# Padding a mixture-of-experts row table in pairs of experts: 128 partitions and two regions per transfer

## The chip, the cores and the metric

The kernel runs on one core of a Trainium2 chip. The metric is the time of the program on the device, in microseconds (us), as the median of several runs. The engines are TensorE (matrix products), VectorE, ScalarE and GpSimd (elementwise work; GpSimd also issues indirect DMAs), and SyncE, which here issues nearly all other DMAs. 16 DMA engines move the data. Every engine runs its own list of instructions and waits on semaphores.

## The reference

One transformer layer on x of 8 sequences x 256 tokens x 256 features: causal attention with 16 heads of 16, then a mixture of 64 experts of which each token uses 8.

```python
def reference(x, wq, bq, ..., gate_w, w13, w2):
    x = x + attention(layernorm(x))            # 16 heads of 16, causal, softmax in fp32
    t = layernorm(x).reshape(-1, 256)          # 2048 tokens
    probs = softmax(t @ gate_w.T)              # 64 experts
    topk_w, topk_idx = top_k(probs, 8)
    combine = (one_hot(topk_idx, 64) * topk_w[..., None]).sum(axis=1)
    for e in range(64):                        # every expert, weight 0 where not chosen
        g, u = t @ w13[e][:128].T, t @ w13[e][128:].T
        out += combine[:, e:e+1] * ((silu(g) * u) @ w2[e].T)
    return x + out.reshape(x.shape)
```

## The kernel before

**Attention** goes batch by batch (8 batches, `NB`), and in a batch by pairs of heads (8 pairs, `PAIRS`; the program calls one pair of one batch a unit). The queries and keys of a batch, each split in a high and a low part, are written by SyncE to a DRAM tensor `parts` (`parts_out`) and read back in another layout as `q_stack` and `k_stack` (`stacks(b, half)`, one half for four pairs of heads). TensorE's first score product of a half waits for its stacks. The semaphore `s0_done` counts pairs of heads whose score products are done.

**Routing.** Two batches later in the same loop, VectorE finds the eight experts of each token and its place in each expert's region. GpSimd then scatters the token's row (256 features, 64 probabilities, 64 small indices; `RW` = 352 words, 1408 bytes) to the DRAM tensor `routed`, eight times per tile of 128 tokens. `routed` has one region of `REG` = 2176 rows per expert. The rows of an expert that are used by its products are the first `CAP` = 320; more are treated after the loop over experts.

**Padding.** Rows of a region that no token fills must hold zeros and an index that makes the send skip them. So before anything is scattered, all 64 regions get their first rows filled from a tile `pad_rows` in SBUF. VectorE fills that tile at the start; SyncE issues the transfers (`fill`), eight ahead of the first batch's parts, then two at each pair of heads until all 64 are out, which is at the fourth pair of the fourth batch. GpSimd waits for all of them (`prefill_done`) before its first scatter.

**Order on SyncE.** SyncE's list is written out by hand. At each pair of heads it waits for `s0_done`. After the fourth pair of a batch it first issues the next batch's parts and the first half of its stacks; after the eighth pair the second half; then the padding of that step. All its DMAs go through one queue.

**Experts.** Four experts' weights (`wexp`) and rows (`xt`, 320 rows) are in flight; each expert is two products and one back, with inputs split in two fp32r parts. GpSimd sends weighted results by indirect DMA to `pairs`, from where the eight results of a token are read and summed at the end.

Of the kernel before, what the change touches and what calls it, by code (L numbers as in the profile page):

```python
# [8 lines left out]
NE, TOPK, INTER = 64, 8, 128  # L9
P = 128  # L10
# [6 lines left out]
CAPT = 3  # L17
HALF_P = P // 2
CAP = 2 * P + HALF_P
FILL_P, FILL_T = 112, 3  # L20
REG = T + P
PRC = D
RW = D + NE + NE // 2
# [10 lines left out]
MAX_OVER = 115  # L34
STACK_DMAS = 16 * 6
HALF = PAIRS // 2
FIRST_FILLS, STEP_FILLS = 8, 2
EARLY = 6
VALUES_AT = 4
LOOP_B = (2, 6)  # L40
# [5 lines left out]
def program(nc, x, wq, wk, wv, wo, bqk, bv, bo, gate, experts, consts, y):  # L46
# [4 lines left out]
    routed = nc.dram_tensor("routed", [NE * REG, RW], fp32, kind="Internal").ap()  # L51
# [6 lines left out]
    with ctx:  # L58
        def sb(name, shape, dt=fp32):
            return ctx.enter_context(nc.sbuf_tensor(name, shape, dt))  # L60

        def sem(name):
            return ctx.enter_context(nc.semaphore(name))
# [20 lines left out]
        pad_rows = sb("pad_rows", [P, FILL_T, RW])  # L84
# [113 lines left out]
        prefill_done, ranks_ready = sem("prefill_done"), sem("ranks_ready")  # L198
# [26 lines left out]
        def carry_wait(eng):  # L225


            eng.sem_inc(s_held, 1)
# [46 lines left out]
        def unit(b, s):  # L275
            return b * PAIRS + s
# [7 lines left out]
        def _(sp):  # L284
# [9 lines left out]

            def fill(first, n):

                with sp.Fori(first, first + n) as e:
                    sp.dma_start(routed[bass.ds(e * REG, FILL_P * FILL_T), :].rearrange("(p t) d -> p (t d)", p=FILL_P),
                                 pad_rows[0:FILL_P, :, :].rearrange("p t d -> p (t d)")).then_inc(prefill_done, 16)

            def held(s, value):
                wait(sp, s, value)
# [3 lines left out]
            def parts_out(b):  # L306

                held( stacks_in[1], b * STACK_DMAS)
                for i in range(2):
                    held( qkl_ready[i], b + 1)  # L310
                    sp.dma_start(parts[i].rearrange("v c p t -> p v c t"),
                                 qkp[i][:, :, :].bitcast(fp32).rearrange("p v (c t) -> p v c t", c=DC)).then_inc(qk_out[i], 16)

            def stacks(b, half):

                held( s0_done, unit(b - 1, (half + 1) * PAIRS // 2))
                cols = slice(half * HALF, (half + 1) * HALF)

                held( qk_out[0], b * 16 + 16)
                if isinstance(b, int) and b == 0:  # L320
                    sp.wait_ge(s_empty, 1)
                for r in range(2):
                    rows = slice(r * P // 2, (r + 1) * P // 2)
                    for v in range(2):
                        sp.dma_start(qs[r * P // 2 + v:(r + 1) * P // 2:2, r, cols, :].bitcast(fp32)
                                     .rearrange("p s t -> p (s t)"),
                                     parts[0, v, half, rows, :].rearrange("(d s) t -> d (s t)", s=HALF)
                                     .unsqueeze(1).broadcast_to([HD, 2, HALF * SEQ])).then_inc(stacks_in[half], 16)
                held( qk_out[1], b * 16 + 16)
                for g in range(2):  # L330
                    sp.dma_start(ks[g:P:2, cols, :].bitcast(fp32).rearrange("p s t -> p (s t)"),
                                 parts[1, :, half].rearrange("v (d s) t -> d v (s t)", s=HALF)).then_inc(stacks_in[half], 16)

            fill(0, FIRST_FILLS)
            parts_out(0)
            stacks(0, 0)
            stacks(0, 1)
            filled, peeled = FIRST_FILLS, 0
            while filled < NE:
                for s in range(1, PAIRS + 1):  # L340
                    sp.wait_ge(s0_done, unit(peeled, s))
                    if s == PAIRS // 2:
                        parts_out(peeled + 1)
                        stacks(peeled + 1, 0)
                    if s == PAIRS:
                        stacks(peeled + 1, 1)
                    if filled < NE:
                        fill(filled, STEP_FILLS)
                        filled += STEP_FILLS
                peeled += 1  # L350
            with sp.Fori(peeled, NB - 1) as b:
                parts_out(b + 1)
# [42 lines left out]
            with sp.If(total > 0):  # L395
                with sp.Fori(0, total) as t:
                    row = sp.value_load(over_table[bass.ds(t, 1), 0:1], min_val=0, max_val=NE * REG - P)
                    e = sp.value_load(over_table[bass.ds(t, 1), 1:2], min_val=0, max_val=NE - 1)
# [33 lines left out]
        @block.gpsimd  # L432
        def _(pool):
            pool.memset(qs[:, :, :, :].bitcast(fp32).rearrange("p r s t -> p (r s t)"), 0.0).then_inc(s_empty, 1)
            for i, (part, whole) in enumerate(zip(split, raw)):
                pool.wait_ge(ws_rounded, i + 1)
                pool.tensor_tensor(part[1][:, :, :], whole[:, :, :], part[0][:, :, :].bitcast(fp32), ALU.subtract)\
                    .then_inc(ws_split, 1)
            pool.wait_ge(bias_ready, 1)
            pool.wait_ge(s_x0, 16)  # L440
            pool.wait_ge(s_xrest, 16)
            for b in range(NB):
                pool.tensor_tensor(xb[:, b * QT:b * QT + QT, :], xall[:, b * QT:b * QT + QT, :],
                                   bos[:, :].unsqueeze(1).broadcast_to([P, QT, D]), ALU.add).then_inc(xb_ready, 1)
            pool.wait_ge(prefill_done, 16 * NE)

            def routable(b):
                pool.wait_ge(rowx_ready, b + 1)
                pool.wait_ge(probs_ready, b + 1)
                pool.wait_ge(slots_ready, b + 1)  # L450

            def scatter(b, ks):
                for k in ks:
                    for t in range(b * QT, (b + 1) * QT):
                        pool.indirect_dma_start(  # L455
                            out=routed, out_offset=bass.IndirectOffsetOnAxis(ap=slots[:, t, k:k + 1], axis=0),
                            in_=rows[:, t, :], in_offset=None).then_inc(scattered[k], 16)

            def send(q, k):
                pool.wait_ge(oa_out, q * 4 + k + 1)  # L460
                carry_wait(pool)
                for j in range(2):
                    pool.indirect_dma_start(  # L463
                        out=pairs, out_offset=bass.IndirectOffsetOnAxis(ap=tok[k][:, j:j + 1], axis=0),
                        in_=osb[k][:, j, :], in_offset=None, bounds_check=T * TOPK - 1,
                        oob_is_err=False).then_inc(sent[k], 16)
                if k % 2 == 1:
                    pool.wait_ge(ob_out, q * 4 + k + 1)
                    carry_wait(pool)
                    pool.indirect_dma_start(  # L470
                        out=pairs, out_offset=bass.IndirectOffsetOnAxis(ap=tok_two[k // 2][:, 0:1], axis=0),
                        in_=osb_two[k // 2][:, :], in_offset=None, bounds_check=T * TOPK - 1,
                        oob_is_err=False).then_inc(sent_two[k // 2], 16)


            order = list(reversed(range(TOPK)))
            for b in range(NB - 2):
                routable(b)
                scatter(b, order)
            routable(NB - 2)  # L480
            scatter(NB - 2, order[:EARLY])
            routable(NB - 1)
            scatter(NB - 1, order[:EARLY])
            for i, k in enumerate(order[EARLY:]):
                for b in range(NB - 2, NB):
                    scatter(b, [k])
                if i > 0:
                    send(0, i - 1)
            for k in range(TOPK - EARLY - 1, 4):
                send(0, k)  # L490
            with pool.Fori(1, NE // 4) as q:
                for k in range(4):
                    send(q, k)
            pool.wait_ge(ov_stored, 16)
            total = pool.value_load(over_table[0:1, 3:4], min_val=0, max_val=MAX_OVER)
            with pool.If(total > 0):
                with pool.Fori(0, total) as t:
                    pool.wait_ge(v_osb, t + 1)
                    carry_wait(pool)
                    pool.indirect_dma_start(  # L500
                        out=pairs, out_offset=bass.IndirectOffsetOnAxis(ap=tok[0][:, 0:1], axis=0),
                        in_=osb[0][:, 0, :], in_offset=None, bounds_check=T * TOPK - 1,
                        oob_is_err=False).then_inc(v_sent, 16)
# [783 lines left out]
```

## Time and profile before

| | |
|---|---|
| median of 3 runs | 652.46 us (649.91 to 656.49) |
| profiled execution | 651.79 us, span 649.9 us |
| granted TensorE clock, mean | 0.863 of full |
| busy, share of the span | TensorE 72%, VectorE 72%, ScalarE 58%, GpSimd 50% |
| DMA | 173.00 MB, mean 266 GB/s |

No engine is busy all the time: the attention stage (to about 305 us), the stage of experts (to about 590 us) and the final sum have different limits. An average over the span therefore says little about a change in one stage; the timelines and windows of that stage do.

### The profile page before, as it was taken

To read this page: it belongs to the slowest core of one execution; us is meant where nothing else is said; L and a number is where in the kernel's file an instruction comes from. 1 tells how busy PE (TensorE), PEld (TensorE's weight loads), DVE (VectorE), ACT (ScalarE), POOL (GpSimd) and SP (SyncE) were. 2 spreads that over 40 slices of the span, in tenths; PEclk is the share of its full clock that TensorE was granted. 3 is DMA by queue.
4 is the path that set the end of the run, shared out by engine and by line. 5 is a ranking of instruction groups with operands and counts; after the bars stand their busy time and mean duration, and the time that the engine had idled before them with its cause. 6 is when DMAs were issued, how large, how long until landed. Compare 5 with 4: busy or idle time off the path is not lost.

```text
span 649.9 us, 13669 instructions
## 1 busy us (share of the span) xinstructions
PE 465.5 (72%) x3577; PEld 425.3 (65%) x3577; DVE 468.1 (72%) x1334; ACT 379.6 (58%) x1159; POOL 328.1 (50%) x305
## 2 busy tenths in 40 slices
PE   1487969687788798864086999999999989971000
PEld 1476858575677676752076999899989989960000
DVE  4345667657488877675675889899888879852777
ACT  2256758656577787661075777787777768730000
POOL 4230000000377777757777677877777667871000
PEclk9867889879698998897579999999999989985555
DMA  8878889889775767554498989999998879935995
GB/s 271 303 249 284 292 264 313 281 290 328 236 259 212 263 220 268 196 174 169 172 299 258 284 282 294 293 300 296 303 301 277 283 244 296 289 130 216 374 369 215
DMA packets 70978, 173.00 MB, mean 266 GB/s; under 512 B 12917, under 2 KB 30741, under 8 KB 68896
## 3 DMA queue, kind: packets, MB, share of 16 engines
q1 hardware_dynamic: 55024, 132.73, 63.1%
q0 software_dynamic: 15920, 39.88, 16.1%
q8 instruction: 14, 0.23, 0.2%
q14 instruction: 20, 0.16, 0.1%
HBM read 91.75 MB, written 85.12 MB: 272 GB/s over the span
## 4 chain that ended last, share of the span: by engine, by line
issue 18%; POOL 15%; DMA 11%; DVE 8%; PE 6%; ACT 3%; POOLq 1%; DVEq 1%; SPq 0%; ACTq 0%
POOL pairs L463 10%; DMA pairs<-osb_two,tok_two 5%; DMA rows<-pairs 4%; POOL routed L455 3%; DMA xall<-pairs 2%; ACT pr L818 2%; POOL pairs L470 1%; PE bank L700 1%; PE bank L550 1%; DVE nm L1028 1%; DVE xlo L1169 1%; PE bank L594 1%; DVE rows L1232 1%; DVE osb_two L1207 1%; ACT osb L901 0%
## 5 line engine op out<-in xcount | busy, mean ns | idle before, releaser
L455 POOL DMA_INDIRECT routed<-rows,slots x128 | 127.3, 994 | 177.8 <-DMA routed<-pad_rows 134.5
L463 POOL DMA_INDIRECT pairs<-osb,tok x128 | 146.6, 1146 | 50.1 <-issue 40.7
L818 ACT ACTIVATE pr<-bank,nm 128x256 f32<-128x256 f32 (+1 forms) x256 | 104.1, 418 | 79.1 <-DVE nm L1028 76.6
L1028 DVE TENSOR_REDUCE nm<-bank 128x2 f32<-128x512 f32 x64 | 44.1, 690 | 64.9 <-PE bank L569 64.1
L700 PE MATMUL bank<-xhi,whi 128*128 128x320 f32 x256 | 85.6, 334 | 0.0
L700 PE MATMUL bank<-xlo,whi 128*128 128x320 f32 x256 | 80.1, 313 | 0.0
L700 PE MATMUL bank<-xhi,wlo 128*128 128x320 f32 x256 | 80.1, 313 | 0.0
L710 PE MATMUL bank<-cst,xt 128*128 128x128 f32 x384 | 55.5, 282 | 31.8 <-DMA xt<-routed 17.9
L710 PEld LDWEIGHTS bank<-cst,xt 128*128 128x128 f32 x384 | 43.4, 145 | 37.9 <-issue 19.2
L1169 DVE TENSOR_TENSOR xlo<-bank,xhi 128x320 fp32r<-128x320 f32 x128 | 56.5, 480 | 7.9 <-ACT xhi L872 6.7
L1174 DVE TENSOR_TENSOR wlo<-wexp,whi 128x768 fp32r<-128x768 f32 x64 | 60.6, 948 | 0.2 <-ACT whi L877 0.2
L895 ACT CAST hhi<-hT 128x320 fp32r<-128x320 f32 x64 | 29.4, 460 | 53.3 <-DVE hT L1188 53.3
L872 ACT CAST xhi<-bank 128x320 fp32r<-128x320 f32 x128 | 48.4, 435 | 17.8 <-PE bank L710 17.6
L700 PE MATMUL bank<-whi,hhi 128*128 128x256 f32 x192 | 54.6, 284 | 0.6 <-DVE hlo L1192 0.6
L700 PE MATMUL bank<-whi,hlo 128*128 128x256 f32 x192 | 54.5, 284 | 0.0
L700 PE MATMUL bank<-wlo,hhi 128*128 128x256 f32 x192 | 54.3, 283 | 0.0
L901 ACT ACTIVATE osb<-bank,wgt 128x256 f32<-128x256 f32 x128 | 53.4, 468 | 0.9 <-PE bank L700 0.9
L877 ACT CAST whi<-wexp 128x768 fp32r<-128x768 f32 x64 | 53.8, 842 | 0.0
L567 PE MATMUL bank<-k_stack,q_stack 128*128 128x128 f32 x128 | 29.5, 317 | 33.1 <-ACT pr L818 32.0
L579 PE MATMUL bank<-cst,pr 128*128 128x128 f32 x256 | 52.0, 299 | 0.8 <-ACT pr L818 0.6
L818 ACT ACTIVATION_READ_ACCUMULATOR pr<-bank,nm 128x1 f32 x256 | 51.7, 202 | 0.0
L563 PE MATMUL bank<-k_stack,q_stack 128*128 128x256 f32 x128 | 33.5, 346 | 23.7 <-DMA k_stack<-parts 23.7
(172 smaller groups left out, 1294.9 us busy)
## 6 DMA issues: line engine op xcount, KB each, us to landing
routed<-pad_rows SPq DMA_DIRECT2D x64, 462.0 KB, 5.5
wexp<-experts_dram SPq DMA_DIRECT2D x65, 384.0 KB, 3.5
xt<-routed SPq DMA_DIRECT2D x64, 352.0 KB, 3.5
q_stack<-parts SPq DMA_DIRECT2D x64, 128.0 KB
k_stack<-parts SPq DMA_DIRECT2D x32, 256.0 KB
xall<-pairs SPq DMA_DIRECT2D x8, 1024.0 KB, 7.0
rows<-pairs SPq DMA_DIRECT2D x8, 1024.0 KB, 7.3
xt<-routed SPq DMA_DIRECT2D x64, 88.0 KB, 4.1
```

The source lines that it names most:

```text
L455: pool.indirect_dma_start(out=routed, out_offset=bass.IndirectOffsetOnAxis(ap=slots[:, t, k:k + 1], axis=0), in_=rows[:, t, :], in_offset= ...
L463: pool.indirect_dma_start(out=pairs, out_offset=bass.IndirectOffsetOnAxis(ap=tok[k][:, j:j + 1], axis=0), in_=osb[k][:, j, :], in_offset=N ...
L579: pe.transpose(ps_t[h][:, (1 + kt) * P:(2 + kt) * P], pr1[s % 2][:, h, kt * P:(kt + 1) * P], ident)
L700: last = pe.matmul(dst, a, b, start=(c == i == j == 0), stop=(c == chunks - 1 and i == 1))
L710: last = pe.transpose(ps_tx[c][:, tile_cols(k, j)], xt[k][:, j, c * P:(c + 1) * P], ident)
L818: last = act.activation(dst[s % 2][:, h, :], src[:, h * n:(h + 1) * n], ACT.Exp, bias=nm[:, s % 2, maxima + h:maxima + h + 1], scale=1.0, ...
L872: act.copy(xhi[k % 2][:, c, :], ps_tx[c][:, used(k)]).then_inc(xh_ready[c], 1)
L877: act.copy(whi[k][:, :], wexp[k][:, :]).then_inc(wh_ready, 1)
L901: last = act.activation(osb[kk][:, j, :], ps_oa[kk % 2][:, j * D:(j + 1) * D], ACT.Copy, scale=wgt[kk][:, j:j + 1])
L1028: dve.reduce_max(nm[:, s % 2, 0:2], ps_s1[s % 2][:, :].rearrange("p (h k) -> p h k", h=2), axis=AX.X, negate=True).then_inc(nm1_ready, 1)
L1169: dve.tensor_tensor(xlo[k % 2][:, c, :], ps_tx[c][:, used(k)], xhi[k % 2][:, c, :].bitcast(fp32), ALU.subtract).then_inc(xl_ready[c], 1)
L1174: dve.tensor_tensor(wlo[k][:, :], wexp[k][:, :], whi[k][:, :].bitcast(fp32), ALU.subtract).then_inc(wl_ready, 1)
```

## The change

`fill` writes the first `CAP` = 320 rows of two experts' regions in one transfer. The source is the whole tile, 128 partitions with five rows each (before: 112 partitions with three rows, 336 rows for one expert). The destination runs over 64 groups of five rows, then over the two experts. There are 32 transfers for 64. Four pairs go ahead of the first batch's parts, two more right behind the first batch's stacks, and then one pair at each pair of heads until all are out, which is at the second pair of the fourth batch.

```diff
-FILL_P, FILL_T = 112, 3
+FILL_T = 2 * CAP // P
...
-FIRST_FILLS, STEP_FILLS = 8, 2
+FIRST_FILLS, MORE_FILLS = 4, 2
...
             def fill(first, n):
-                with sp.Fori(first, first + n) as e:
-                    sp.dma_start(routed[bass.ds(e * REG, FILL_P * FILL_T), :].rearrange("(p t) d -> p (t d)", p=FILL_P),
-                                 pad_rows[0:FILL_P, :, :].rearrange("p t d -> p (t d)")).then_inc(prefill_done, 16)
+                regions = routed.rearrange("(e r) d -> e r d", r=REG)
+                with sp.Fori(first, first + n) as pair:
+                    two = regions[bass.ds(pair * 2, 2), 0:CAP, :]
+                    sp.dma_start(two.rearrange("e (a t) d -> a e (t d)", t=FILL_T),
+                                 pad_rows[:, :, :].rearrange("p t d -> p (t d)")).then_inc(prefill_done, 16)
...
             stacks(0, 0)
             stacks(0, 1)
-            filled, peeled = FIRST_FILLS, 0
-            while filled < NE:
+            fill(FIRST_FILLS, MORE_FILLS)
+            filled, peeled = FIRST_FILLS + MORE_FILLS, 0
+            while filled < NE // 2:
                 for s in range(1, PAIRS + 1):
                     sp.wait_ge(s0_done, unit(peeled, s))
...
-                    if filled < NE:
-                        fill(filled, STEP_FILLS)
-                        filled += STEP_FILLS
+                    if filled < NE // 2:
+                        fill(filled, 1)
+                        filled += 1
...
-            pool.wait_ge(prefill_done, 16 * NE)
+            pool.wait_ge(prefill_done, 16 * (NE // 2))
```

The change moves DMAs on SyncE's list. Its rows name the tile written and the tile read; a row with a branch closes a small loop, so one DMA row can run several times. First, the start of attention, before the change: behind the first batch's stacks (L325, L331) stands the padding of the first pair of heads, a loop of two.

```order
L311 DMA parts<-q_parts 128x4x256
L311 DMA parts<-k_parts 128x4x256
L325 DMA q_stack<-parts 32x1x1024 x4
L331 DMA k_stack<-parts 64x1x1024 x2
L325 DMA q_stack<-parts 32x1x1024 x4
L331 DMA k_stack<-parts 64x1x1024 x2
L297 UNCONDITIONAL_BRANCH
L297 ISA
L298 DMA routed<-pad_rows 112x1056
L297 REGISTER_ALU
L297 COMPARE_AND_BRANCH
```

The same place after the change, again on SyncE: a loop of two pairs of experts comes first, and the padding of the first pair of heads (one transfer) follows it.

```order
L327 DMA q_stack<-parts 32x1x1024 x4
L333 DMA k_stack<-parts 64x1x1024 x2
L298 UNCONDITIONAL_BRANCH
L298 ISA
L300 DMA routed<-pad_rows 64x2x1760
L298 REGISTER_ALU
L298 COMPARE_AND_BRANCH
L298 UNCONDITIONAL_BRANCH
L300 DMA routed<-pad_rows 64x2x1760
L298 REGISTER_ALU
L298 COMPARE_AND_BRANCH
```

Four experts more are thus padded ahead of the second batch's parts. Second, the end of the padding in the fourth batch, on SyncE before the change: the padding of the third pair of heads, the parts and half of the stacks of the fifth batch, the last padding, the other half.

```order
L298 DMA routed<-pad_rows 112x1056
L297 REGISTER_ALU
L297 COMPARE_AND_BRANCH
L311 DMA parts<-q_parts 128x4x256
L311 DMA parts<-k_parts 128x4x256
L325 DMA q_stack<-parts 32x1x1024 x4
L331 DMA k_stack<-parts 64x1x1024 x2
L297 UNCONDITIONAL_BRANCH
L297 ISA
L298 DMA routed<-pad_rows 112x1056
L297 REGISTER_ALU
L297 COMPARE_AND_BRANCH
```

And after it:

```order
L300 DMA routed<-pad_rows 64x2x1760
L298 REGISTER_ALU
L298 COMPARE_AND_BRANCH
L313 DMA parts<-q_parts 128x4x256
L313 DMA parts<-k_parts 128x4x256
L327 DMA q_stack<-parts 32x1x1024 x4
L333 DMA k_stack<-parts 64x1x1024 x2
L327 DMA q_stack<-parts 32x1x1024 x4
L333 DMA k_stack<-parts 64x1x1024 x2
```

The last padding now stands ahead of the fifth batch's parts, at the second pair of heads, and nothing stands between the two halves of the stacks.

## Rows read from the trace of the kernel before

**Rows 1.** The chain of waits: start us, us, what.
```profile
312.29 0.96 POOL routed L455
...
343.43 0.93 POOL pairs L463
```
**Rows 2.** Timeline of GpSimd: start us, us, instruction, idle time before it and its releaser.
```profile
172.63 1.12 POOL L455 DMA_INDIRECT routed<-rows,slots  x1 [134.54 <-DMA routed<-pad_rows]
...
279.95 0.96 POOL L455 DMA_INDIRECT routed<-rows,slots  x1 [4.13 <-issue]
...
300.91 0.96 POOL L455 DMA_INDIRECT routed<-rows,slots  x1 [0.99 <-issue]
```
**Rows 3.** Timeline of VectorE ahead of 279.95 us.
```profile
278.77 0.41 DVE L1107 TENSOR_SCALAR rows<-rank_in,cst 128x64 int16<-128x64 f32 x2
```
**Rows 4.** Waits: who, for whom, us in total, times, longest.
```profile
PE bank L563 <- DMA k_stack<-parts: 23.7, 5, 8.6
```
**Rows 5.** Timeline of TensorE: first (L563) and last (L571) score products.
```profile
95.95 0.79 PE L563 MATMUL bank<-k_stack,q_stack 128*128 128x256 f32 x2 [3.46 <-DMA k_stack<-parts]
...
124.31 0.42 PE L571 MATMUL bank<-causal_b,ident_b 128*128 128x256 bf16 x1
...
132.35 0.79 PE L563 MATMUL bank<-k_stack,q_stack 128*128 128x256 f32 x2 [5.52 <-DMA k_stack<-parts]
...
146.06 0.27 PE L571 MATMUL bank<-causal_b,ident_b 128*128 128x256 bf16 x1
...
162.32 0.42 PE L571 MATMUL bank<-causal_b,ident_b 128*128 128x256 bf16 x1
...
169.20 0.79 PE L563 MATMUL bank<-k_stack,q_stack 128*128 128x256 f32 x2 [4.32 <-DMA k_stack<-parts]
...
197.95 0.27 PE L571 MATMUL bank<-causal_b,ident_b 128*128 128x256 bf16 x1
...
227.61 0.27 PE L571 MATMUL bank<-causal_b,ident_b 128*128 128x256 bf16 x1
```
**Rows 6.** Timeline of SyncE's issues.
```profile
47.78 0.40 SPq L311 DMA_DIRECT2D parts<-q_parts  x1
...
146.20 9.89 SPq L298 DMA_DIRECT2D routed<-pad_rows  x8
156.35 1.75 SPq L311 DMA_DIRECT2D parts<-q_parts  x1
```
**Rows 7.** The tile of the padding: durations in ns, min/median/max, first and last start.
```profile
L298 SPq DMA_DIRECT2D routed<-pad_rows x64: 316/912/2771, 6.5 to 167.2; - x64
L917 DVE MEMSET pad_rows<- x1: 858/858/858, 1.0 to 1.0; 128x960 f32 x1
```
**Rows 8.** Windows: length, busy us of each engine, granted clock, DMA share, GB/s.
```profile
14.00:24.00 10.00, 8.32 (x37) 8.03 (x38) 2.28 (x4) 2.92 (x6) 2.27 (x2) 1.00 1.03 399
37.00:43.00 6.00, 4.79 (x21) 4.33 (x22) 2.74 (x6) 3.04 (x14) 1.09 (x1) 0.50 0.90 287
43.00:46.00 3.00, 3.00 (x21) 2.94 (x21) 1.42 (x4) 2.16 (x6) 0.00 (x0) 0.71 0.28 94
76.00:85.00 9.00, 8.73 (x82) 7.62 (x86) 6.67 (x17) 7.44 (x30) 0.00 (x0) 1.00 0.99 334
112.00:121.00 9.00, 7.65 (x79) 6.26 (x80) 7.56 (x32) 5.84 (x26) 0.00 (x0) 1.00 0.98 325
122.00:124.00 2.00, 0.41 (x2) 0.41 (x2) 1.71 (x7) 1.91 (x9) 0.00 (x0) 0.82 1.01 344
133.00:142.00 9.00, 8.99 (x82) 7.93 (x82) 6.03 (x20) 5.77 (x21) 0.00 (x0) 0.78 0.95 315
149.00:157.00 8.00, 6.24 (x70) 5.25 (x70) 5.71 (x18) 4.31 (x18) 0.00 (x0) 1.00 0.99 343
...
606.00:614.00 8.00, 0.00 (x0) 0.00 (x0) 5.51 (x10) 0.00 (x0) 0.00 (x0) 0.50 0.99 378
```
**Rows 9.** TensorE's first instruction.
```profile
11.67 1.09 PE L515 MATMUL bank<-cst,xn 128*128 128x128 f32 x4 [11.67 <-DMA bos<-bo_dram]
```

## The prediction

> **What bounds the kernel now.** I read the chain of waits first, backwards from the end [rows 1]. From 312.29 to 343.43 us it is GpSimd alone: the last scatters of routed rows, then the first send of an expert's result. GpSimd's timeline says what these hang on [rows 2]. It waits 134.54 us for the padding and starts to scatter at 172.63, one scatter each 1.27 us (0.96 and a gap of 0.30). By 275.8 it has caught up with attention: it sits 4.13 us and goes on at 279.95, just after VectorE has written the indices of that batch (278.77) [rows 3]; it waits for a batch once more ahead of 300.91. So attention sets when the last rows are scattered. An earlier end of the padding, alone, only makes the gap of 4.13 longer, and GpSimd could start 3.8 us later for nothing.
>
> So the padding matters only if it slows attention. TensorE's waits say that it does [rows 4]: 23.7 us in five waits are for the stacks of keys and queries, the longest, 8.6, at the very first score. Three others stand at the first score product of a batch [rows 5]: 3.46 us at 95.95 (third batch), 5.52 at 132.35 (fourth), 4.32 at 169.20 (fifth), 13.3 in all. After the padding has ended there is none. The last score products of the batches [rows 5] give lengths of 38.0 us (fourth, 124.31 to 162.32), 35.6 (fifth), and then 29.7 (sixth, 197.95 to 227.61).
>
> SyncE's timeline shows the cause [rows 6]. Padding is issued in blocks of eight transfers, which take 9.89 us, although one can be issued in 316 ns [rows 7]: SyncE is held by the transfers ahead. TensorE is through the fourth pair of heads of the fourth batch at 146.06 [rows 5], but the parts that this releases go out only at 156.35 [rows 6]. And the windows say what holds it [rows 8]: while padding is written the DMA engines are busy 0.95 to 0.99 of the time. From the second batch to the start of the fifth they bound attention, not TensorE.
>
> **The change, part by part.** The account is of the time that the DMA engines need for everything ahead of the fifth batch's stacks, the last that are late; what the first eight experts cost is apart.
>
> Bytes and rate. Before, one transfer carries 112 x 4224 = 473,088 bytes. After, one carries 128 x 7040 = 901,120 bytes for two experts, where two old ones carry 946,176: 5% less. The old rate is the mean of four windows full of padding [rows 8], (334 + 325 + 315 + 343) / 4 = 329 GB/s: 1.44 us each. The new rate is shown nowhere, and is the term that counts. Slow end: the same 329 GB/s, 2.74 us a pair. Fast end: what the same padding reached in 14 to 24 us, before the loop over heads, 399 GB/s at a share of 1.03 [rows 8], so 387, and 2.33 us a pair; loads in pieces of 8 KB come close (378). Between them lies the one other transfer to DRAM in the same queue and stage, the parts. They come from all 128 partitions and reach 344 GB/s with pieces of only 1 KB [rows 8], more than the padding with pieces of 4 KB from 112 partitions. That speaks for a gain from all partitions and longer pieces but proves no 387. I take the middle, 2.5 us a pair (360 GB/s).
>
> Amount. The old queue has 27 steps of two transfers there: 54 x 1.44 = 77.8 us. The new one has two pairs right behind the first stacks and 26 single ones: 28 x 2.5 = 70.0 us, and with these all the padding is out, while the old order leaves two transfers for later. Difference 7.8 us (slow end 76.7, so 1.1; fast end 65.2, so 12.6).
>
> The move. The two early pairs go where the DMA engines have room: they are busy 0.90 in 37 to 43 us and 0.28 in 43 to 46 [rows 8], so 0.6 + 2.2 = 2.8 us are idle. That much of the new work is hidden. What it costs: five pairs, 12.5 us, stand ahead of the second batch's parts and, begun a little before 37, end near 49; these parts go out at 47.78 [rows 6], and what they feed is needed only when the second batch starts, four pairs of heads later. If that cover were gone, the surplus of about 1 us would be paid; I put it at nothing.
>
> Together the fifth batch's stacks come 7.8 + 2.8 = 10.6 us sooner (slow 3.9, fast 15.4). That can't be worth more than the 13.3 us of waits that are there.
>
> The start. Eight old transfers at 399 GB/s take 9.5 us, four new ones 9.0. The first parts queue behind them, so the first score comes perhaps 0.3 us sooner (0 to 0.6). SyncE saves 32 issues, all hidden, since it is held by the transfers ahead. VectorE's first fill of the source tile grows from 960 to 1600 elements (858 ns [rows 7], then 1430) and the second in proportion, some 0.7 us in all, ahead of the first norm; but TensorE's first work waits to 11.67 for a load and not for VectorE [rows 9]. Hidden; without the cover 0.7.
>
> What the earlier end sets off. The last padding goes out near 150 instead of 167, so GpSimd starts to scatter about 15 us earlier, beside the parts and stacks of the fifth batch and no longer after them. A scatter moves 128 x 1408 = 180,000 bytes each 1.27 us [rows 2], 142 GB/s, 36% of 399. The parts and half of the stacks are 2.1 MB, 6.2 us at 340 GB/s; beside scatters all the way they would take 9.7. A loss of 0 to 3.5; GpSimd waits for the last landing first, and the stacks are partly limited by their own issue, so I take 1.
>
> GpSimd's start moves by more than attention does, and all that follows hangs on its last scatters, so the saving goes through to the end: 10.6 + 0.3 - 1 = 9.9 us. The profiled execution took 651.79 us (span 649.9), 0.67 under the median of the runs. 651.79 - 9.9 = 641.9; on the median of 652.46, 642.6.
>
> **The rivals.**
> A. The padding gets an undisturbed rate. If 112 partitions load the paths unevenly, full use gives 8/7 of 329, 376 GB/s, 2.40 us a pair, and 77.8 - 67.2 + 2.8 = 13.4 us; the cap of 13.3 then decides. 13.3 + 0.3 - 1 = 12.6: 639.9, and down to 636 if TensorE, without its breaks, is granted its full clock more often (0.78 of full in 133 to 142, 1.00 in 112 to 121 [rows 8], so partly at 1.2 instead of 2.4 GHz). Against it: 399 GB/s were reached from 112 partitions too, so these are not the whole cause. The Trainium skill (SBUF — State Buffer, "Door 1: The DMA port swizzle") has this as a rule: DMA reaches partitions through 16 ports of eight partitions each, so 112 leave some ports half used; by it the old padding could not pass 7/8 of the page's 436 GB/s, an estimate of 381, and the trace's 399 does not agree.
> B. The rate stays at 329. For it: same tile, queue and stage. Then 3.9 + 0.3 - 1 = 3.2: 649.3.
> C. As B, and the scatters beside the fifth batch's stacks cost all of 3.5, a new wait for part of the old one: 651.8, no difference. Also here: the stacks are late for another cause than padding. Against that, only padding stands ahead of the parts that go out 10.3 us late.
> D. Slower. What took the padding from 399 to 329 GB/s inside the loop isn't known. It may act more on longer pieces, or on writes that go to two regions 3 MB apart by turns. It decides from 77.8 + 2.8 = 80.6 us for 28 pairs, which is 2.88 us a pair or 313 GB/s. If the same factor, 0.82, strikes once more: 271 GB/s, 3.33 us a pair, 93.1 us, so 12.5 later, and with 1 - 0.3 for the rest 665.7. Against it: pieces of 8 KB reach 378 GB/s.
>
> **How the numbers follow.** Forecast (345 to 375 GB/s; 640 to 646): 0.43. A: 0.22. B: 0.20. C: 0.08. D: 0.07. A measurement of this kernel tells about 1%, 6.5 us, from no change. Below 645.9 lie A, nearly all of the forecast and a little of B: 0.66. Above 659 lies D: 0.07. The rest is 0.27. The range goes from A's low end, 635.5, to just short of C, 651.5; D, most of C and a small tail below stay out.
>
> **What would show each step.** GB/s in windows full of padding: 345 or more (forecast), about 329 (B), under 313 (D). TensorE's waits at the third, fourth and fifth batch: 13.3 us shrink to some 3. The fifth batch's parts go out near 146 instead of 156.35. The DMA engines are busy in 43 to 46 us. GpSimd's wait for the padding ends near 156, and its gap at the sixth batch grows to some 10 us. From the last score product to the end it takes as long as before; if that differs by over 2 us, the last step is wrong. The forecast as a whole is wrong if the waits for stacks stay although the padding is faster.

## The result and the profile after

The changed kernel takes 633.16 us (median of 4 runs, 629.0 to 637.34) against 654.44 for the kernel before in the same comparison (4 runs). The ratio is 0.969, with a 95% interval of 0.964 to 0.974: faster by about 3%. The forecast was 642.6 with a range of 635.5 to 651.5, so the time lies outside the range, on the side of the larger gain. The direction was right; the amount is about double. The profiled execution took 632.01 us, its span 630.2, 19.7 less than before.

The windows full of padding come first, since the rate was the open term. They answer to [rows 8]; the columns are as there.

```profile
14.00:24.00 10.00, 9.07 (x40) 8.37 (x39) 2.48 (x8) 3.50 (x7) 1.19 (x1) 1.00 1.00 407
37.00:43.00 6.00, 5.32 (x26) 4.86 (x25) 2.74 (x6) 2.92 (x11) 0.03 (x1) 0.50 1.01 421
43.00:46.00 3.00, 3.00 (x25) 3.00 (x24) 2.08 (x4) 2.75 (x12) 0.00 (x0) 0.87 0.85 343
70.00:76.00 6.00, 5.78 (x48) 5.44 (x47) 3.85 (x8) 5.09 (x17) 0.00 (x0) 1.00 1.02 424
118.00:124.00 6.00, 4.79 (x40) 4.12 (x38) 4.67 (x17) 5.52 (x21) 0.00 (x0) 1.00 1.01 421
131.00:136.00 5.00, 4.30 (x29) 3.58 (x27) 3.45 (x12) 4.78 (x20) 0.00 (x0) 1.00 1.01 422
```

In the loop over heads the padding now runs at 421 to 424 GB/s in these windows, where it ran at 315 to 343. A pair of experts takes 901,120 bytes / 422 GB/s = 2.14 us, against 2.88 for the two old transfers.

TensorE's waits for the stacks, in the list of waits of the kernel after (answers to [rows 4]); L566 is the old L563.

```profile
PE bank L566 <- DMA k_stack<-parts: 8.1, 1, 8.1
```

Only the very first is left. The three waits of 3.46, 5.52 and 4.32 us at the third to fifth batch [rows 5] are gone altogether. So is the fifth wait of [rows 4], which stood inside the fourth batch, at its second half of the stacks. Its row in TensorE's timeline of the kernel before:

```profile
150.66 0.50 PE L563 MATMUL bank<-k_stack,q_stack 128*128 128x256 f32 x2 [1.84 <-DMA k_stack<-parts]
```

A pair of heads ends its score products with line L574, the old L571. TensorE's timeline of the kernel after shows that line for the last pair of the third to sixth batch (117.42, 146.98, 176.51, 206.00) and for the first pair of the fourth and fifth (120.52, 150.12):

```profile
117.42 0.27 PE L574 MATMUL bank<-causal_b,ident_b 128*128 128x256 bf16 x1
...
120.52 0.27 PE L574 MATMUL bank<-causal_b,ident_b 128*128 128x256 bf16 x1
...
146.98 0.42 PE L574 MATMUL bank<-causal_b,ident_b 128*128 128x256 bf16 x1
...
150.12 0.27 PE L574 MATMUL bank<-causal_b,ident_b 128*128 128x256 bf16 x1
...
176.51 0.27 PE L574 MATMUL bank<-causal_b,ident_b 128*128 128x256 bf16 x1
...
206.00 0.27 PE L574 MATMUL bank<-causal_b,ident_b 128*128 128x256 bf16 x1
```

The fourth, fifth and sixth batch now take 29.6, 29.5 and 29.5 us, where the fourth and fifth took 38.0 and 35.6. SyncE shows why. In its timeline the parts for the fifth batch go out at 132.22 (before: 156.35 [rows 6]), and nothing holds their issue (0.37 us instead of 1.75). The score products of the fourth pair of heads, which release them, begin their last row at 131.86, so the parts leave as soon as they may:

```profile
126.65 3.13 SPq L300 DMA_DIRECT2D routed<-pad_rows  x3
132.22 0.37 SPq L313 DMA_DIRECT2D parts<-q_parts  x1
```

GpSimd's timeline, answering to [rows 2]:

```profile
138.30 1.12 POOL L458 DMA_INDIRECT routed<-rows,slots  x1 [101.28 <-DMA routed<-pad_rows]
...
229.57 0.96 POOL L458 DMA_INDIRECT routed<-rows,slots  x1 [9.22 <-DVE rows L1110]
...
258.26 0.95 POOL L458 DMA_INDIRECT routed<-rows,slots  x1 [8.76 <-DVE rows L1110]
```

It starts 34 us earlier, and then waits twice, for the rows of the fifth and of the sixth batch. The sixth batch's scatters start at 258.26 instead of 279.95. That is 21.7 us. The last score product is 21.7 earlier too, which shows in the row of that line over the whole span, first and last start (before: 34.8 to 285.3):

```profile
L574 PE MATMUL bank<-causal_b,ident_b x64: 272/273/421, 33.4 to 263.6; 128*128 128x256 bf16 x64
```

From there to the end of the span it is 366.6 us, against 364.6 before; two of the 21.7 us are given back in the stage of experts of this one execution. The other kernels below have 362 to 368 us there, so these two are within what that stretch does by itself.

### The profile page after: what moved, and what is told of

The parts are those of the page before. It is cut to its first block, busy times and chain, and to the rows that moved or that the text cites. A ratio compares the mean times of both kernels' runs of the same rounds, so it can differ in the third digit from the quotient of the medians.

```text
span 630.2 us, 13457 instructions
## 1 busy us (share of the span) xinstructions
PE 453.1 (72%) x3577; PEld 415.2 (66%) x3577; DVE 467.1 (74%) x1334; ACT 379.1 (60%) x1159; POOL 332.4 (53%) x305
## 4 chain that ended last, share of the span: by engine, by line
issue 19%; POOL 15%; DMA 13%; DVE 9%; PE 5%; ACT 3%; POOLq 1%; DVEq 1%; SPq 0%; ACTq 0%
POOL pairs L466 9%; DMA pairs<-osb_two,tok_two 6%; POOL routed L458 4%; DMA rows<-pairs 4%; DMA xall<-pairs 2%; ACT pr L821 2%; POOL pairs L473 2%; PE bank L553 1%; DVE xlo L1172 1%; PE bank L703 1%; DVE nm L1031 1%; DVE osb_two L1210 1%; DVE rows L1235 1%; ACT osb L904 1%; DVE hT L1191 0%
## 5 line engine op out<-in xcount | busy, mean ns | idle before, releaser
L458 POOL DMA_INDIRECT routed<-rows,slots x128 | 125.5, 980 | 158.0 <-DMA routed<-pad_rows 101.3
L466 POOL DMA_INDIRECT pairs<-osb,tok x128 | 152.4, 1191 | 48.0 <-issue 41.2
L898 ACT CAST hhi<-hT 128x320 fp32r<-128x320 f32 x64 | 29.5, 460 | 57.2 <-DVE hT L1191 56.9
L570 PE MATMUL bank<-k_stack,q_stack 128*128 128x128 f32 x128 | 29.0, 311 | 36.4 <-ACT pr L821 34.8
L570 PEld LDWEIGHTS bank<-k_stack,q_stack 128*128 128x128 f32 x128 | 21.1, 206 | 46.7 <-ACT pr L821 45.6
L582 PE MATMUL bank<-cst,pr 128*128 128x128 f32 x256 | 49.9, 291 | 0.8 <-ACT pr L821 0.6
```

The lines of the kernel that those rows point to most:

```text
L458: pool.indirect_dma_start(out=routed, out_offset=bass.IndirectOffsetOnAxis(ap=slots[:, t, k:k + 1], axis=0), in_=rows[:, t, :], in_offset= ...
L466: pool.indirect_dma_start(out=pairs, out_offset=bass.IndirectOffsetOnAxis(ap=tok[k][:, j:j + 1], axis=0), in_=osb[k][:, j, :], in_offset=N ...
L570: pe.matmul(ps_s0[:, h * P:(h + 1) * P], qs[:, h, s, 0:P], ks[:, s, 0:P], start=(h == 0), stop=False)
L582: pe.transpose(ps_t[h][:, (1 + kt) * P:(2 + kt) * P], pr1[s % 2][:, h, kt * P:(kt + 1) * P], ident)
```

## The experiments

Nine kernels. "Fifth batch" is the start of the last score product (L571) of that batch's first pair of heads, in the profiled execution; there the account of DMA time ends. The rate is that of windows full of padding inside the loop over heads. Each ratio is to the kernel before in the same comparison, where its median was 653.4 to 655.0 us.

| kernel | source of one transfer, piece | rate, GB/s | fifth batch at, us | median, us | ratio to before, 95% interval |
|---|---|---|---|---|---|
| before | first 112 partitions, 4224 B | 329 | 170.3 | 653.4 | 1 |
| after | all 128, 7040 B | 422 | 150.1 | 633.2 | 0.969 (0.964 to 0.974) |
| e1 | as after | 419 | 151.9 | 633.1 | 0.970 (0.961 to 0.979) |
| e2 | as before | 319 to 324 | 171.4 | 654.9 | 1.004 (1.000 to 1.009) |
| e3 | all 128, 4224 B | 416 | 160.3 | 644.7 | 0.989 (0.985 to 0.993) |
| e4 | first 64, 7040 B | 209 to 212 | 208.4 | 692.3 | 1.062 (1.047 to 1.076) |
| e5 | first 80, 5632 B | 290 | 182.4 | 666.8 | 1.020 (1.013 to 1.028) |
| e7 | as after, 40% more bytes | 415 | 176.2 | 657.2 | 1.004 (1.000 to 1.009) |
| e8 | every second, 64 in all, 7040 B | 399 to 406 | 152.1 | 636.1 | 0.972 (0.965 to 0.979) |

e6 and e9 put all padding first and are read by their windows.

### e1: the new transfers in the old order

```diff
--- the kernel after
-FIRST_FILLS, MORE_FILLS = 4, 2
+FIRST_FILLS, MORE_FILLS = 4, 0
...
-            fill(FIRST_FILLS, MORE_FILLS)
```

> The new transfers (128 partitions, two experts, 7040-byte pieces), but issued in the old order: four pairs ahead of the first parts, none behind the first stacks, one at each pair of heads, so 28 steps. If the rate of the transfers carries the gain and the early pairs only fill an idle spot of 2.8 us: time near 634 to 638, windows full of padding at about 420 GB/s, batches of 29 to 30 us. Rival, the move carries it: the time comes back to 645 or more.

Measured: 633.05 us, just under the expected 634 to 638, and the windows as expected. The early pairs are worth nothing that the medians can show (633.05 and 633.16 us, ratios 0.970 and 0.969, the first known to about 1%). In this kernel the DMA engines are busy only 0.55 of the time in 37 to 43 us and 0.36 in 43 to 46, and no wait for stacks at the third to fifth batch comes back. Its profiled execution has the last score product at 267.1, 3.5 us later than the changed kernel's; whether the order or the execution makes that difference was not separated.

```profile
43.00:46.00 3.00, 3.00 (x23) 2.94 (x23) 2.09 (x4) 2.75 (x12) 0.00 (x0) 0.81 0.36 150
58.00:64.00 6.00, 2.69 (x22) 2.27 (x21) 3.74 (x12) 4.18 (x18) 0.00 (x0) 1.00 1.01 419
```

### e2: the move alone

```diff
--- the kernel before
+            fill(FIRST_FILLS, 4)
-            filled, peeled = FIRST_FILLS, 0
+            filled, peeled = FIRST_FILLS + 4, 0
```

> The old transfers (112 partitions, one expert, 4224-byte pieces) in the new order: eight experts first, four more right behind the first stacks, then two at each pair of heads, 26 steps. By the account of DMA time this gives back the 2.8 us of idle time and two transfers less (2.9 us) ahead of the fifth batch's parts: 5 to 6 us faster than before, about 648, with 329 GB/s in windows full of padding and waits for stacks left at the third to fifth batch. Rival, the move is worth little: 652 to 654.

Measured: 654.88 us, a ratio of 1.004 (1.000 to 1.009). My expectation had counted wrongly. Ahead of the fifth batch's parts this order has 4 + 52 = 56 old transfers against 54, so two more, not fewer: +2.9 us, less the 2.8 of idle time. The account of the prediction itself gives nothing, as was measured, and it gives the third batch 4 x 1.44 - 2.8 = 3.0 us later: TensorE waits 8.10 us there, up to 98.74, where it waited 3.46, up to 95.95 [rows 5].

```profile
98.74 0.79 PE L564 MATMUL bank<-k_stack,q_stack 128*128 128x256 f32 x2 [8.10 <-DMA k_stack<-parts]
```

### e3 and e4: all partitions with short pieces, half of them with long ones

```diff
--- the kernel before
-FILL_P, FILL_T = 112, 3
+FILL_P, FILL_T = 128, 3        # e3
+FILL_P, FILL_T = 64, 5         # e4
```

> The kernel before with padding from 128 partitions instead of 112, three rows each, so 384 rows of one region and 14% more bytes; still one expert and 4224-byte pieces per transfer. Theory P (the loss came from using 112 partitions): windows full of padding at 390 to 410 GB/s, 541 KB in 1.36 us against 1.44, so 4 us of 54 transfers less and a time 3 to 8 us under before. Theory L (pieces of 4 KB lose time inside the loop over heads, longer ones don't): the rate stays near 330, 1.64 us a transfer, 11 us more ahead of the fifth batch, a time 8 to 12 us over before.

> The kernel before with padding from 64 partitions, five rows each: 320 rows of one region, 7040-byte pieces, 5% fewer bytes than before, the order of before. Theory L (the length of the pieces is what matters): above 400 GB/s, 1.1 us a transfer, and a time near that of the changed kernel, 633 to 638. Theory P (all 128 partitions are needed): 330 GB/s or less, 1.37 us or more, a time from 648 up to well over before; if half the partitions halve the rate, about 200 GB/s and 700 us or more.

Measured: 644.72 and 692.31 us. Theory P holds in both, theory L in neither, though both sizes lie a little beside it: e3 is 8.7 us faster than the kernel before, where 3 to 8 were expected, and e4 stays under the 700 expected for half the rate. e3 writes 14% more bytes with pieces as short as before and is 1.1% faster. Windows with padding and next to nothing else in them, of e3, then of e4:

```profile
58.00:64.00 6.00, 4.24 (x26) 3.85 (x24) 4.17 (x15) 3.32 (x15) 0.00 (x0) 0.78 1.03 416
```

```profile
70.00:76.00 6.00, 5.79 (x54) 5.12 (x58) 3.48 (x8) 4.61 (x19) 0.00 (x0) 0.73 0.99 209
118.00:124.00 6.00, 5.98 (x72) 4.97 (x70) 4.82 (x17) 4.08 (x14) 0.00 (x0) 1.00 0.99 212
```

The length of the pieces is a small part: 422 GB/s with 7040 bytes against 416 with 4224. Half the partitions, the first 64, have half the rate while the DMA engines show busy 0.99. So the share of busy time did not tell that the old padding ran below what the engines can do.

### e5: 80 partitions

```diff
--- the kernel before
-FILL_P, FILL_T = 112, 3
+FILL_P, FILL_T = 80, 4
```

> The kernel before with padding from 80 partitions, four rows each: 320 rows of one region, 5632-byte pieces. If the rate goes with the share of partitions that the source covers (64 gave about 220 GB/s in the loop, 128 gave 420), 80 give at most 275 GB/s: 450,560 bytes in 1.64 us or more, at least 54 x 0.2 = 11 us more DMA time ahead of the fifth batch than before, 662 to 675 us. Rival: only a source that fills 128 partitions is fast and any other loses a fifth: about 330 GB/s, 1.37 us, 648 to 653.

Measured: 666.82 us. The rate, 290 GB/s, is over the expected bound of 275, and far from 330:

```profile
118.00:124.00 6.00, 4.51 (x40) 4.12 (x40) 3.71 (x12) 3.31 (x14) 0.00 (x0) 1.00 0.99 290
```

So the rate is not in proportion to the number of partitions: 80 of 128 would give 263 GB/s of the 421 that all of them have, and 112 would give 368, where the kernel before has 329.

### e8: every second partition

The runs so far don't tell whether it is the number of partitions that counts or which ones. e8 takes 64 again, spread over all 128.

```diff
--- the kernel before
-FILL_P, FILL_T = 112, 3
+FILL_P, FILL_T = 64, 5
...
-                                 pad_rows[0:FILL_P, :, :].rearrange("p t d -> p (t d)")).then_inc(prefill_done, 16)
+                                 pad_rows[0:P:2, :, :].rearrange("p t d -> p (t d)")).then_inc(prefill_done, 16)
```

> The kernel with padding from 64 partitions and 7040-byte pieces, but from every second partition of the 128 instead of the first 64. If what counts is how many partitions (or that there are all 128), it is as slow as the first 64: 215 to 240 GB/s in the loop, about 690 us. If what counts is which paths the partitions share, and the first 64 share half of them while every second one touches all: well above 300 GB/s, up to 420, and 633 to 655 us.

Measured: 636.11 us, 56 us under e4, from the same number of partitions, pieces and bytes and in the same order of issue. Windows of e8:

```profile
70.00:76.00 6.00, 5.78 (x49) 5.47 (x49) 3.56 (x7) 5.09 (x17) 0.00 (x0) 1.00 0.99 406
88.00:94.00 6.00, 5.95 (x39) 5.56 (x39) 4.17 (x10) 4.48 (x18) 0.00 (x0) 0.75 0.97 403
133.00:142.00 9.00, 8.20 (x66) 7.10 (x66) 7.03 (x22) 7.44 (x31) 0.00 (x0) 1.00 0.98 399
```

So it is which partitions the source touches. With 64 transfers, one expert each, and the old order, e8 has a ratio of 0.972, against 0.969 for the whole change.

The Trainium skill has this rule (SBUF — State Buffer, "Door 1: The DMA port swizzle"): DMA reaches the partitions through 16 ports, partitions 0 to 63 lie on the eight even ones, and 64 to 127 on the odd ones, so a tile on the first 64 has half the bandwidth. That page of the Trainium skill gives about 218 GB/s for them; this case has 209 to 212, and agrees. By the port table of that page of the Trainium skill every second partition touches all 16, and e8's 399 to 406 GB/s agree too. The estimate that the prediction drew from the same page of the Trainium skill for 112 partitions, 381 GB/s, is not what the loop shows: its 315 to 343 lie below it.

### e6 and e9: all padding first, from 112 and from 128 partitions

```diff
--- the kernel before
-FIRST_FILLS, STEP_FILLS = 8, 2
+FIRST_FILLS, STEP_FILLS = 64, 2
...
-            while filled < NE:
+            while peeled < 4:
...
-FILL_P, FILL_T = 112, 3        # e9 only
+FILL_P, FILL_T = 128, 3        # e9 only
```

> The kernel before with all 64 old transfers ahead of the first parts, so that they run for some 80 us while the other engines have next to nothing to do. It asks why the old padding had 399 GB/s at 14 to 24 us and 329 in the loop. Theory 1, the work of the other engines slows it: 390 to 400 GB/s throughout, the last one out near 85 us. Theory 2, the 16 DMA engines fall out of step with each other and then meet at the same partitions: the rate falls to some 330 GB/s after a while although the engines idle, the last one out near 95 us. Either way the time is far longer, about 700 us.

> All 64 transfers ahead of the first parts again, now from 128 partitions, three rows each (384 rows of a region). The old ones, from 112, fell from 399 to about 320 GB/s there within 20 us, with the other engines idle. If falling out of step costs only where DMA engines must share the way to partitions, and 128 partitions give each its own, the rate stays at 410 to 420 GB/s to the end: 34.6 MB in about 83 us from 14 us on, the last one issued near 92. Rival, any long run of padding falls to 320 GB/s after 20 us: the last one issued near 112.

Measured: 709.64 and 710.98 us, one execution each. In e6 the rate falls, as theory 2 had it, and by more: SyncE is through with the padding at 101 us, not near 95. In e9 it is through at 86, where 92 was expected and 112 by the rival. Windows of 10 us of e6; after 44 us nothing but padding runs:

```profile
14.00:24.00 10.00, 8.58 (x40) 7.83 (x39) 2.61 (x9) 3.51 (x7) 1.04 (x1) 1.00 1.03 399
24.00:34.00 10.00, 0.00 (x0) 0.00 (x0) 2.61 (x13) 0.00 (x0) 6.96 (x6) 0.58 1.00 356
34.00:44.00 10.00, 0.00 (x0) 0.00 (x0) 0.00 (x0) 0.00 (x0) 2.83 (x3) 0.50 0.97 317
...
74.00:84.00 10.00, 0.00 (x0) 0.00 (x0) 0.00 (x0) 0.00 (x0) 0.00 (x0) 0.50 0.97 319
```

e9, the same windows:

```profile
14.00:24.00 10.00, 8.21 (x39) 7.46 (x37) 2.86 (x10) 3.50 (x7) 0.75 (x1) 1.00 1.03 413
...
34.00:44.00 10.00, 0.00 (x0) 0.00 (x0) 0.00 (x0) 0.00 (x0) 2.54 (x3) 0.50 1.03 415
...
74.00:84.00 10.00, 0.00 (x0) 0.00 (x0) 0.00 (x0) 0.00 (x0) 0.00 (x0) 0.50 1.02 414
```

The rate from 112 partitions falls from 399 to 317 GB/s and is 319 with every other engine idle, so the work of the other engines is not the cause. From 128 it stays. The first 10 us of padding in the kernel before showed a rate that it can't keep. That the 16 DMA engines run free of each other at first and meet on the way to the same partitions once they have drifted apart fits the fall but was not seen itself: the windows do not tell the engines apart.

e6 shows one thing more: how long a batch takes when no padding runs beside attention. The last score products of its third to fifth batch in TensorE's timeline:

```profile
198.41 0.27 PE L571 MATMUL bank<-causal_b,ident_b 128*128 128x256 bf16 x1
...
227.92 0.42 PE L571 MATMUL bank<-causal_b,ident_b 128*128 128x256 bf16 x1
...
257.38 0.27 PE L571 MATMUL bank<-causal_b,ident_b 128*128 128x256 bf16 x1
```

That is 29.5 us a batch, as in the changed kernel.

### e7: the new transfers with 40% more bytes

```diff
--- the kernel after
+                    sp.dma_start(regions[bass.ds(pair * 2, 1), CAP:CAP + 2 * P, :].rearrange("e (p t) d -> p (e t d)", p=P),
+                                 pad_rows[:, 0:2, :].rearrange("p t d -> p (t d)")).then_inc(prefill_done, 16)
...
-            pool.wait_ge(prefill_done, 16 * (NE // 2))
+            pool.wait_ge(prefill_done, 2 * 16 * (NE // 2))
```

> The changed kernel with a second transfer behind each one: 256 rows more in one of the two regions, from all 128 partitions, in the place behind the rows that are used; 40% more padding bytes, 1,261,568 per pair. By the account of DMA time, with 420 GB/s for it, 3.0 us a pair: 28 x 3.0 = 84 us ahead of the fifth batch's parts against the 77.8 + 2.8 us of the kernel before. Then the waits for the stacks are back and the time is near that of the kernel before or a little over, 650 to 662. Rival, padding no longer bounds attention by a wide margin or never did: 633 to 640.

Measured: 657.17 us, inside the expected span. With 84 us of padding in the account against 80.6 at the break-even, the three waits for stacks are back, and the fifth batch starts at 176.2, 5.9 later than before, for 3.4 in the account. Some of the 5.9 comes from outside the account, since the four pairs ahead of the first batch carry 40% more too: the wait at the very first score is 12.1 us instead of 8.6. From e7's timeline of TensorE:

```profile
101.56 0.79 PE L568 MATMUL bank<-k_stack,q_stack 128*128 128x256 f32 x2 [8.59 <-DMA k_stack<-parts]
...
138.70 0.79 PE L568 MATMUL bank<-k_stack,q_stack 128*128 128x256 f32 x2 [3.69 <-DMA k_stack<-parts]
...
175.09 0.79 PE L568 MATMUL bank<-k_stack,q_stack 128*128 128x256 f32 x2 [5.98 <-DMA k_stack<-parts]
```

This shows that the DMA time of the padding is what attention waited for.

## Why the prediction missed

**Right.** Padding is off the chain of waits and acts through the stacks: e4, e5 and e7 lengthen it and bring the waits back or make them longer. GpSimd's earlier start gives nothing by itself, and attention's gain passes to the end. The direction follows from that. Rival D, two regions by turns or longer pieces, is out: 422 GB/s.

**Wrong: the rate, the term that counted.** I took the middle, 2.5 us a pair (360 GB/s), between 329 and 387. It is 2.14 us (422 GB/s), above even the fast end. In the account: 28 x 2.14 = 59.9 us instead of 70.0, so 77.8 - 59.9 + 2.8 = 20.7 us where I had 10.6. Measured: the fifth batch starts 20.2 us earlier, 1.4 of them from the start of attention. That 20.7 and 20.2 lie so close is partly luck. The account holds only while the DMA engines bound attention, and here they no longer do: the parts leave as soon as TensorE releases them, and a batch takes as long as in e6, with no padding beside it. Where the padding still binds, the account has the sign right and is off by several us: e3 is 54 x 1.30 = 70.2 us of padding, 7.6 less than before, and its fifth batch comes 10.1 earlier; e5 is 54 x 1.55 = 83.7, 5.9 more, and it comes 12.1 later. Two readings misled me. I took 399 GB/s in 14 to 24 us for the undisturbed rate; e6 shows that it is a rate of the first 20 us only. And I held it against rival A that 112 partitions had reached 399. What A said, that 112 partitions load the paths unevenly, fits e3, e8 and e9. It is shown for the first 64; for 112 it is an inference, as no run takes 112 partitions and spreads them otherwise. The parts, from all 128 partitions and faster with 1 KB than the padding with 4 KB, pointed the right way, though their 344 GB/s are far from 422 too.

**Wrong: the cap of 13.3 us.** This is the step that put the time outside the range. With the measured rate and the cap the prediction would still have said 639.9 us, as for rival A, or 636 with that rival's gain in clock, both inside the range. Rival A had the mechanism, but was cut off at the sum of the three waits at L563. The batches lost more than that. Between the last score product of one batch and that of the next one's first pair, the kernel before had 7.2, 9.2 and 8.0 us and now has 3.4, 3.1 and 3.1, which is 14.8. And the other seven pairs of heads of such a batch took longer too. Those of the fourth batch, before and after, in windows of the same work:

```profile
133.50:162.30 28.80, 23.94 (x214) 20.61 (x213) 21.86 (x72) 19.98 (x77) 0.00 (x0) 0.91 0.92 309
```

```profile
120.50:147.00 26.50, 22.69 (x216) 19.23 (x215) 21.92 (x72) 20.82 (x79) 6.87 (x7) 0.99 0.96 338
```

28.8 us at a granted clock of 0.91 and 26.5 at 0.99. With the third (27.2 to 26.2) and the fifth batch (27.7 to 26.4) that is another 4.6. Together 19.4, where I had 13.3. Both parts could be read from the lengths of the batches in [rows 5]: 38.0 and 35.6 us against 29.7 are 14.2 already, the third batch apart. For the fourth batch the traces name two causes. One is the wait of 1.84 us inside it, shown above: it is what is left of the 23.7 us of [rows 4] after the first wait and the 13.3, and the prediction did not count it. The other is the clock. In the first half TensorE is busy nearly all the time in both kernels, and takes 1.1 us longer for about the same products at a granted clock of 0.88, behind its wait of 5.52, than at 1.00:

```profile
133.50:148.00 14.50, 14.43 (x126) 12.96 (x125) 10.86 (x30) 11.21 (x41) 0.00 (x0) 0.88 0.87 282
```

```profile
120.50:134.00 13.50, 13.32 (x128) 11.60 (x127) 11.06 (x30) 12.25 (x43) 0.00 (x0) 1.00 1.01 365
```

The two add up to more than the batch's 2.3 us, so they overlap in part. The third and the fifth batch were not separated.

**The smaller terms.** The move into the idle spot: nothing, as its own two sides (2.8 us hidden, two transfers more ahead of the fifth batch) add up to with the old transfers; e2 shows that, and e1 shows no gain from it with the new ones. The start: the first score is 1.4 us sooner, not 0.3; of these, 1.1 is TensorE's first load, which lands at 10.6 instead of 11.67 [rows 9] and at 10.2 to 11.8 in the experiments, whichever padding they have. Scatters beside the fifth batch's stacks: I took 1 us of a possible 3.5. The fifth batch shows no wait for its stacks and is as long as its neighbours, 29.5 us, so it is nothing in this kernel, where the stacks are in time. GpSimd's wait for the padding ends at 138.3, not near 156; the idle time at 43 to 46 us shrinks from 0.72 to 0.15 of the window, worth nothing.

**What stays open.** The rest between e8 and the changed kernel (0.972 and 0.969) is within the intervals. The new kernel is at the pace that attention has without padding, 29.5 us a batch as in e6, so a still faster padding has nothing left to give at the third to sixth batch. Why the rate from 112 partitions falls with time, and what sets the rates of 80 and 112 partitions between those of 64 and 128, stays open.

## What to carry to other kernels

Before costing a DMA by its bytes, look at which partitions it touches: a source on the first 64 ran at 209 GB/s and one on every second of 128 at 406, at the same share of busy DMA time, 0.99. Take the rate from a stretch that is long and late, not from the first transfers of a burst. And when a wait at the head of a stage goes, bound the gain by how much longer the stage is than its undisturbed neighbours, not by the wait alone.

## What the runs showed of the hardware

- Padding from the first 64, 80 and 112 partitions ran at 209 to 212, 290 and 315 to 343 GB/s; from all 128 at 415 to 424; from every second partition (64 in all) at 399 to 406.
- From 112 partitions a steady stream ran at 399 GB/s in 14 to 24 us, at 317 in 34 to 44 and at 319 in 74 to 84, then with no other engine at work; from 128 it held 413 to 416 for 80 us.
- Pieces of 4224 and 7040 bytes from all partitions differ by little: 416 and 422 GB/s.
